# A graph network on one core: messages formed only for nodes that are sent from, and one gate product moved between the two halves of a step

## What was changed

Each node gets a flag that tells whether any edge names it as `dst` (196 indirect stores of 8 bytes a row in stage 1, beside the counting; three of every four `hot_hi` tiles move from POOL to DVE). The ranks take five quantities instead of two, and nodes are put in the order: neither, only `dst`, both, only `src`. All nodes with the flag then lie within one window of 25088 places, so messages are formed for 49 windows of 512 places in the second half, three chunks behind the states, from states loaded back from DRAM. The first half forms no messages, nor does init for the following step. In steps s = 0, 1, 2 `W_hn h` is formed in the first half for all 49 chunks, evacuated by ACT and DVE in turn; step s = 3 keeps every third chunk.

```diff
+                    if i >= FL0:                       # stage 1, POOL
+                        for j in range(done, min(done + FLC, EC)):
+                            pool.indirect_dma_start(flag_tab, ... flag_at[:, j:j + 1] ..., flag[:], ...)
-                    for q in range(EQ):
-                        nc.gpsimd.tensor_scalar(hot_hi[:, i % HR, q, :], iota_w[:], hif[:, j:j + 1], None, ...)
+                    nc.gpsimd.tensor_scalar(hot_hi[:, i % HR, EQ - 1, :], iota_w[:], hif[:, j:j + 1], None, ...)
+                def ones_of_high(i, q):                # stage 1, DVE, q = 0, 1, 2
+                    nc.vector.tensor_scalar(hot_hi[:, i % HR, q, :], iota_w[:], hif[:, j:j + 1], None, ALU.is_equal)
...
+                for q in range(5):                     # ranks, DVE (before: range(2))
+                    dve.wait_ge(s_pe3, 2 * (q + 1))
+                    do(nc.vector.tensor_tensor_scan(upto[:], ones_w[:], ps[h], 0.0, ALU.mult, ALU.add))
+                    st.mark(nc.vector.tensor_copy(total[:, q:q + 1], upto[:, HI - 1:HI]))
+                    do(nc.vector.tensor_tensor(rank[:, q], upto[:], ps[h], ALU.subtract))
+                    do(nc.vector.tensor_tensor(rank[:, q], rank[:, q], ps[h + 1], ALU.add))
...
-                    if i >= 2:                         # init, PE
-                        next_messages(i - 2)
...
-        AHEAD = [(s, i, i // 3) for s in range(FIN1) for i in range(1, HALF, 3)] + [(FIN1, i, i) for i in range(HALF)]
+        AHEAD = [(s, i, i) for s in range(FIN0) for i in range(HALF)] + [
+            (FIN0, i, i // 3) for i in range(1, HALF, 3)] + [(FIN1, i, i) for i in range(HALF)]
...
+                def load_window(s, i):                 # SP
+                    sp.wait_ge(s_hst[b % 2], 16 * hst_n[b])
+                    sp.dma_start(hm[n % 2][:], ht_tab[(s + 1) % 2][:, bass.ds(at[0], CW)]).then_inc(s_ml[n % 2], 16)
...
+                def messages(s, i):                    # PE
+                    for t in range(TPC):
+                        ins = nc.tensor.matmul(psM[:, t, :], hm[n % 2][:, P * t:P * (t + 1)], wmsg[:], ...)
...
-                            if k:                      # PE, first half, each chunk
-                                finish(k - 1)
+                        if s and i == 0:
+                            for j in range(HALF - LAG, HALF):
+                                messages(s - 1, j)
...
-                        if i or s < FIN1:              # PE, second half, each chunk
-                            finish(k - 1)
+                        if s < FIN1 and i >= LAG:
+                            messages(s, i - LAG)
```

More of the change, by code:

```diff
@@ L31 @@
 NACT = EPAD // CW
+FL0, FLC = 5, 5
 LK0 = 120
@@ L109, in build @@
     x2_tab = dram("x2_tab", (NPAD, IDW))
-    ht_tab = dram("ht_tab", (D, NPAD))
+    ht_tab = [dram(f"ht{i}_tab", (D, NPAD)) for i in range(2)]
     hn_tab = dram("hn_tab", (D, EPAD))
-    msg_tab = [dram(f"msg{i}_tab", (NPAD, D)) for i in range(3)]
+    msg0_tab = dram("msg0_tab", (NPAD, D))
+    msg_tab = dram("msg_tab", (EPAD, D))
+    outn_tab = dram("outn_tab", (EPAD, D))
+    flag_tab = dram("flag_tab", (NPAD, 2), I32)
     node_tab = dram("node_tab", (NPAD, 2), I32)
@@ L209, in build @@
             junk = sb("junk", [P, 2, HI], F32, c1)
+            no_flag = sb("no_flag", [P, HI, 2], I32, c1)
+            flag = sb("flag", [P, 2], I32, c1)
+            flag_at = sb("flag_at", [P, EC], I32, c1)
             psT = [pb(f"psT{i}", [P, EQ, P], BF16, c1) for i in range(2)]
@@ L274, in _ @@
                 nc.gpsimd.memset(edge_dst[:], -1).then_inc(s_ms, 1)
+                nc.gpsimd.memset(no_flag[:], 0).then_inc(s_ms, 1)
                 nc.gpsimd.memset(xb[XR][:], 0.0).then_inc(s_ms, 1)
+                nc.gpsimd.memset(flag[:], 1).then_inc(s_ms, 1)
                 pool.wait_ge(s_dig, 1)
+                done = 0
                 for i in range(NCH):
@@ L404, in _ @@
                     ones_of_low(i)
+                    for q in range(EQ - 1):
+                        ones_of_high(i, q)
                 mask(0)
@@ L422, in _ @@
                             ones_of_low(i + 3)
+                        if q and i + 3 < NCH:
+                            ones_of_high(i + 3, q - 1)
                         if q == 1 and i:
@@ L543, in ranks @@
             s_read = stage_sem("rk_read")
-            has = sb("has", [P, HI], F32, c)
+            s_fl = stage_sem("rk_flags")
+            s_quant = stage_sem("rk_quantities")
+            s_taken = stage_sem("rk_taken")
+            s_pay = stage_sem("rk_pay")
+            s_look3 = stage_sem("rk_look")
+            flags = sb("flags", [P, HI, 2], I32, c)
+            quant = sb("rk_quant", [P, 5, HI], F32, c)
+            rank = sb("rk_rank", [P, 5, HI], F32, c)
+            total = sb("rk_total", [P, 5], F32, c)
+            upto = sb("rk_upto", [P, HI], F32, c)
             ones_w = sb("ones_w", [P, HI], F32, c)
-            upto_hi = sb("upto_hi", [P, 2, HI], F32, c)
-            rank = sb("rank", [P, 2, HI], F32, c)
-            late = sb("late", [P, HI], F32, c)
+            place = sb("rk_place", [P, HI], F32, c)
+            other = sb("rk_other", [P, HI], F32, c)
             row_p = sb("row_p", [P, HI], I32, c)
@@ L558, in vector @@
                 st.mark(nc.vector.memset(pay0[:, :, 1], -FAR))
-                st.mark(nc.vector.tensor_scalar(late[:], iota_w[:], float(LO), iota_p[:, 0:1], ALU.mult, ALU.add))
+                st.mark(nc.vector.tensor_scalar(place[:], iota_w[:], float(LO), iota_p[:, 0:1], ALU.mult, ALU.add))
                 st.wait()
[L561 to L569, removed]
@@ L588, in vector @@
[L588 to L592, removed]
+                dve.sem_inc(s_pay, 1)
+                dve.wait_ge(s_fl, 16)
+                do(nc.vector.tensor_copy(other[:], flags[:, :, 0]))
+                st.mark(nc.vector.tensor_tensor(quant[:, 0], cnt_lo[:, 0], other[:], ALU.mult))
@@ new lines, in vector @@
+                dve.sem_inc(s_read, 1)
+                do(nc.vector.tensor_tensor(place[:], place[:], rank[:, 3], ALU.subtract))
+                do(nc.vector.tensor_tensor(place[:], place[:], rank[:, 4], ALU.subtract))
+                st.mark(nc.vector.tensor_scalar(place[:], place[:], total[:, 3:4], None, ALU.add))
+                st.mark(nc.vector.tensor_tensor(other[:], rank[:, 3], rank[:, 2], ALU.subtract))
+                st.mark(nc.vector.tensor_scalar(rank[:, 4], rank[:, 4], total[:, 4:5], float(NPAD),
+                                                ALU.subtract, ALU.add))
@@ new lines, in vector @@
+                st.mark(nc.vector.tensor_scalar(rank[:, 1], rank[:, 1], total[:, 0:1], None, ALU.add))
+                st.mark(nc.vector.tensor_scalar(wstart[:], total[:, 4:5], -1.0, float(EPAD), ALU.mult, ALU.add))
+                st.wait()
+                do(nc.vector.tensor_scalar(other[:], other[:], total[:, 2:3], None, ALU.add))
+                choose(place[:], quant[:, 3], other[:])
+                choose(place[:], quant[:, 2], rank[:, 2])
+                choose(place[:], quant[:, 4], rank[:, 4])
@@ new lines, in vector @@
+                choose(rank[:, 1], quant[:, 2], rank[:, 0])
+                do(nc.vector.tensor_scalar(other[:], place[:], float(EPAD), float(-NPAD), ALU.is_ge, ALU.mult))
+                do(nc.vector.tensor_scalar(place[:], place[:], float(EPAD), None, ALU.add))
+                do(nc.vector.tensor_tensor(place[:], place[:], other[:], ALU.add))
+                st.mark(nc.vector.tensor_copy(node_look[:, :, 0], rank[:, 1]))
+                st.mark(nc.vector.tensor_copy(node_look[:, :, 1], place[:]))
@@ L593, in vector @@
+                st.mark(nc.vector.tensor_copy(node_pos[:], place[:]))
+                st.mark(nc.vector.tensor_scalar(slot_at[:], iota_w[:, 0:NACT], float(CW), wstart[:, 0:1],
+                                                ALU.mult, ALU.add))
+                st.wait()
+                dve.sem_inc(s_look3, 1)
                 table_rows(nc, st, node_pos[:], row_p[:], row_t[:])
             def tensor(pe):
[L596 to L599, removed]
+                pe.wait_ge(s_quant, 1)
@@ L601, in sync @@
+                for q in range(5):
+                    if q >= 2:
+                        pe.wait_ge(s_taken, q - 1)
+                    nc.tensor.matmul(ps[2 * (q % 2)], ones[:], quant[:, q], start=True, stop=True).then_inc(s_pe3, 1)
+                    nc.tensor.matmul(ps[2 * (q % 2) + 1], later[:], quant[:, q], start=True, stop=True
+                                     ).then_inc(s_pe3, 1)
             def sync(sp):
-                sp.wait_ge(s_dv3, 5)
+                sp.dma_start(flags[:], flag_tab.rearrange("(p j) w -> p j w", j=HI)).then_inc(s_fl, 16)
@@ L933, in apply0 @@
             s_dv4 = stage_sem("ap_slots")
-            hb = [sb(f"ap_h{i}", [P, RT, D], F32, c) for i in range(AR)]
+            hb = [t[:].rearrange("p q n -> p (q n)")[:, 0:RT * D].rearrange("p (t f) -> p t f", f=D) for t in spare]
```

(177 more changed lines are left out.)

223 lines of the change are left out of this document (129 added, 94 removed).

## The computation

```python
edge_index = jnp.stack([src, dst])            # row = src, col = dst
...
def step(h, _):
    messages = h[col] @ W_msg.T + b_msg
    agg = jax.ops.segment_sum(messages, row, num_segments=num_nodes)
    gi = agg @ W_ih.T + b_ih
    gh = h @ W_hh.T + b_hh
    i_r, i_z, i_n = jnp.split(gi, 3, axis=-1)
    h_r, h_z, h_n = jnp.split(gh, 3, axis=-1)
    r = jax.nn.sigmoid(i_r + h_r)
    z = jax.nn.sigmoid(i_z + h_z)
    n = jnp.tanh(i_n + r * h_n)
    return (1.0 - z) * n + z * h, None
h, _ = jax.lax.scan(step, x, None, length=5)
```

## The kernel as it stood

| what | us |
|---|---|
| median of 3 runs | 5737.11 |
| the profiled execution: its own time | 5728.17 |
| its span | 5726.4 |
| busy, PE / DVE / ACT / POOL | 3872.5 / 3902.4 / 2505.6 / 3394.5 |
| stage 1, 60 to 340: busy DVE / ACT / POOL of 280 | 230.31 / 222.24 / 218.43 |
| convolution 1, 400 to 690: busy DVE / POOL of 290 | 194.18 / 211.85 |
| init, 2660 to 3010: busy PE / DVE of 350 | 306.37 / 273.35 |
| first product of `agg` with `wih` (PE `r_psI`) of the steps s = 1, 2, 3 | in 3800 to 3840, 4320 to 4360, 4880 to 4920 |
| one DVE pass over 128x512 (`r_m`), mean | 0.691 |

### One profiled run, no edit

How to read it: one execution, slowest core, us unless ns; L and a number is a source line. 1 busy time by engine, 2 the same in 40 slices (tenths; PEclk the granted TensorE clock), 3 DMA queues, 4 the chain that set the end, 5 groups by cost and what they waited for, 6 DMA issues and landing times. The chain is left out here.

```text
span 5726.4 us, 58947 instructions
## 1 busy us (share of the span) xinstructions
PE 3872.5 (68%) x14140; PEld 2144.1 (37%) x14140; DVE 3902.4 (68%) x7616; ACT 2505.6 (44%) x4738; POOL 3394.5 (59%) x3399
## 2 busy tenths in 40 slices
PE   6755447501444750004889999999999988996597
PEld 4432223200222320003665555655565545553343
DVE  7876663587666368875777776876687678762276
ACT  6862222211222221103667744864585467444433
POOL 7857777775777727776547501740272047667766
PEclk9987668755766875557999999999999999997899
DMA  5642226775111687764877744764576367765455
GB/s 181 232 167 98 97 97 233 264 254 197 46 46 46 216 260 215 206 171 143 256 249 236 228 158 145 243 218 143 168 246 203 129 196 246 252 217 168 153 191 163
DMA packets 623120, 1056.09 MB, mean 184 GB/s; under 512 B 103800, under 2 KB 256270, under 8 KB 622780
## 3 DMA queue, kind: packets, MB, share of 16 engines
q1 hardware_dynamic: 508124, 837.53, 44.3%
q0 software_dynamic: 100544, 163.41, 10.0%
q10 hardware_dynamic: 14112, 51.39, 2.2%
HBM read 589.57 MB, written 467.96 MB: 185 GB/s over the span
## 5 line engine op out<-in xcount | busy, mean ns | idle before, releaser
L1753 POOL DMA_INDIRECT r_G<-msg_tab,srow x980 | 927.2, 946 | 1189.9 <-issue 1176.8
L826 PE MATMUL l_ps<-cv_V,cv_cwi 128*128 128x448 f32 x896 | 477.5, 701 | 838.4 <-DVEq L813 838.4
L826 PEld LDWEIGHTS l_ps<-cv_V,cv_cwi 128*128 128x128 f32 x896 | 219.8, 253 | 1096.8 <-issue 577.9
L1133 POOL DMA_INDIRECT x_tab<-a_r,node_pos x392 | 380.6, 971 | 227.3 <-issue 113.1
L1969 DVE TENSOR_TENSOR agg<-r_psS,agg 128x128 f32 x980 | 281.4, 287 | 295.4 <-PE r_psS L1846 223.0
L695 POOL DMA_INDIRECT o_tab<-cv_ob,put_idx x392 | 388.4, 991 | 146.9 <-issue 114.3
L1820 PE MATMUL r_psR<-r_hin,whh 128*128 128x512 f32 x882 | 452.9, 595 | 0.9 <-ACT r_ohn L1903 0.9
L687 POOL DMA_INDIRECT cv_M<-h_tab,gat_src x392 | 374.6, 956 | 119.5 <-issue 119.5
L1785 PEld LDWEIGHTS r_psM<-wmsg,r_hnew 128*128 128x128 f32 x2744 | 362.9, 193 | 171.3 <-issue 131.9
L1846 PE MATMUL r_psS<-r_sel,r_G 128*128 128x128 f32 x1960 | 297.0, 299 | 167.8 <-DMA r_G<-msg_tab,srow 167.1
L1480 PE MATMUL i_psNext<-i_rank,row 128*128 128x196 f32 x2 | 1.0, 613 | 566.4 <-DVEq L1402 566.4
(11 more groups left out here) (271 smaller groups left out, 10099.2 us busy)
## 6 DMA issues: line engine op xcount, KB each, us to landing
r_hin<-ht_tab SPq DMA_DIRECT2D x441, 256.0 KB
msg_tab<-r_m SPq DMA_DIRECT2D x392, 256.0 KB
ht_tab<-r_hnew SPq DMA_DIRECT2D x343, 256.0 KB
o_tab<-o_blank SPq DMA_DIRECT2D x98, 512.0 KB, 4.5
st_h<-h_tab SPq DMA_DIRECT2D x98, 512.0 KB, 3.6
st_o<-o_tab SPq DMA_DIRECT2D x98, 512.0 KB, 4.6
r_oin<-ht_tab SPq DMA_DIRECT2D x113, 256.0 KB, 3.8
hn_tab<-r_ohn SPq DMA_DIRECT2D x113, 256.0 KB
```

Source lines behind the costliest of these rows:

```text
L826: ins = nc.tensor.matmul(psO[:, h, 0:HW], cwi[m][:], V[i % 2][m][:, HW * h:HW * (h + 1)], start=m == 0, stop=m == 3)
L1133: pool.indirect_dma_start(x2_tab, bass.IndirectOffsetOnAxis(ap=node_pos[:, j:j + 1], axis=0), rb[i % RR][:, t, :], None).then_inc(s_out[i ...
L1753: pool.indirect_dma_start(G[g % GR][:, q, :], None, msg_tab[s % 3], bass.IndirectOffsetOnAxis(ap=srow[:, j:j + 1], axis=0)).then_inc(s_g[g ...
```

## Timing with the edit

New time over old: 1.0165, so slower.

The changed kernel takes 5828.37 us (median of 8 runs, 5820.81 to 5834.05) against 5733.41 us for the kernel before in the same runs: a ratio of 1.0165, 95% interval 1.0154 to 1.0176. It is 95 us slower. The profiled execution took 5826.81 us, its span is 5825.0 us.

The account below looks back on a forecast made before the run. PE was taken to bound init and the second halves, POOL's gathers the first halves; 40 + 84 - 32 - 35 - 18 = 39 us saved, about 5700 us, taken as 5705 us, range 5645 to 5770 us.

Parts of the forecast that it names:

- That POOL's gathers pace the first halves whatever else is put there: First halves: 196 gathers at 1.24 us each pass in 242.7 us whatever PE does; losing messages and gaining products buys nothing.
- Second halves, 84 us less: Second halves of s = 0, 1, 2: two of three chunks lose a 0.86 us product, 28 us a step, 84 us.
- the way through DRAM at the step's end 8 us more: Step boundaries: last three windows loaded back, multiplied, evacuated and stored before the next gathers; 8 us at each of four, 32 us.
- Stage 1, 35 us more: Stage 1: POOL at 7.7 us a group, three tiles added to DVE; some 0.7 us a group, 35 us in 49 groups.
- Init, 40 us less: Init: PE drops 49 times 0.89 us of messages, about 44 us, counted as 40 since transfers and gathers lie close behind.
- Ranks, 18 us more: Ahead of the first convolution: the ranks grow by thirty-odd small DVE operations, about 18 us.
- The strongest way to a slower kernel: DVE in stage 1 loses 1.7 us a group (83 us), second halves give at most half of 84 us; near 5790 us.

## Afterwards

### Why the forecast of a faster kernel was wrong

The forecast was 5705 us, some 30 us less than before; 5828.37 us were measured. The main cause of the measured outcome: in the first halves of s = 0, 1, 2 the products `W_hn h`, now formed for every chunk, leave for DRAM through two buffers, and the wait for their stores paces the loop at about 5.7 us a chunk, where the gathers need 5.0 us. That is 105.6 us, more than the whole loss of 95 us. With a third buffer and nothing else changed the kernel takes 5728.29 us, level with the one before (ratio 1.0005, 0.9995 to 1.0014). The second cause is stage 1, after which the first convolution starts 67.7 us later; the ranks take 18.3 us more. Against these stand gains of some 68 us in the second halves and 17.6 us in init.

Point by point:

- **That POOL's gathers pace the first halves whatever else is put there, so that products moved into them cost nothing: this step failed, and it turned the sign.** It was right that the gathers paced the kernel before (254 to 255 us a half) and right that TensorE has room. But a product that moves between halves takes an evacuation, a store and a load along. While only every third chunk was formed ahead, two buffers gave a store about five chunks of time. With one in every chunk, the store of one chunk's part is issued only after the first difference of the next chunk, takes 3.1 to 5.0 us to land (median 3.4 to 3.5), and the next write into the same buffer waits for it, with tanh on ACT or the next difference on DVE behind it. ACT and DVE waited 85 to 91 us in each half for these stores, and in the half of s = 2 not at all with a third buffer. The halves took 286 to 295 us, and 253 to 256 us with a third buffer.
- **Second halves, 84 us less, with the way through DRAM at the step's end 8 us more: right for s = 0, 1, 2.** TensorE bounds them, as forecast; a chunk fell to 5.18 us, and from a step's first product with the aggregated messages to the next step's first gather 20.9, 23.8 and 23.3 us were saved where 20 each were forecast. For s = 3, where no product moved, the forecast was 8 us more, and 1.0 us was measured: there the way through DRAM was priced too high.
- **Stage 1, 35 us more: half the size.** The reckoning was a busy time: POOL at 7.7 us a group, and DVE 82% busy with three more passes. Neither busy time sets the pace: with the tiles moved and no flag stored, POOL waits for DVE 6.2 us and more of each group, and the stage is late by 61.1 us all the same. The stage goes round a loop from DVE's moments to ACT's root, ACT's copy of the counts, TensorE and back to DVE. With the three tiles on DVE, ACT's wait for the moments grew from 0.33 to 1.01 us, TensorE's gap from 1.67 to 2.33 us and a group from 6.91 to 7.58 us, all by some 0.67 us; this cost 30.0 us in 49 groups. After about every second such gap the granted clock also fell to 1.2 GHz, which cost another 31.1 us up to the first convolution: with those tiles on DVE and products repeated inside the gap, the clock's mean came back from 0.90 to 0.98, the first convolution started 31.1 us earlier and the time of the kernel fell from 5785.99 to 5760.24 us. The 196 flag stores can account for 6.5 us. The Trainium skill, "TensorE: Matmul & The Clock Gate", section "HAM oscillation — how this bites in real kernels", describes a loop in which the wait of every round drops the clock again. This trace agrees in part: the mean clock of the stage is lower (0.90 against 0.99), but the wait here is for ACT and not for a DMA, and the clock fell after about every second wait, not after each.
- **Init, 40 us less: too large.** 17.6 us were saved. A chunk became 0.31 us shorter (7.17 to 6.86 us) and not 0.89 us: the dropped products had stood partly in a wait of TensorE for ACT's transposed states, which takes 1.35 us now that they are gone.
- **Ranks, 18 us more: right** (18.3 us; the kernel before with only the tiles moved, its ranks as they were, took 0.35 us more there).
- **The strongest way to a slower kernel, as forecast,** was DVE in stage 1 losing 1.7 us a group, together with second halves that give half of their 84 us, near 5790 us. The first leg came nearly true in size (1.4 us a group), though nearly half of it was the clock; the second did not. The loop through the store was not thought of, so that a slower kernel had a chance of 0.25 owes nothing to the main cause.

What stays open: by how much a root computed later on ACT would shorten stage 1's loop, and whether issuing the store a chunk earlier would do what the third buffer did, were not tried. Why the clock fell after about every second of nearly equal gaps, and not after each, no run shows.

### What to carry to other kernels

Work that moves to another stage takes its evacuation, store and load along: count a buffer's round trip there, from the write over the wait for the issuing queue, the landing, and back to the next write, against the stage's time per chunk, before calling that stage free. Here two buffers made a round trip of about 5.7 us inside a chunk of 5.0 us, and one more buffer was worth 100 us. Where no engine is saturated, look for the loop and not for the busiest engine, and look at what a longer gap on TensorE does to its granted clock.

### What the runs showed of the hardware that was not expected

- TensorE's clock fell to 1.2 GHz for about three microseconds after about every second wait of 2.33 us, in groups of 7.58 us that became 9.24 us where it fell; after waits of 1.67 us in groups of 6.91 us it did not (granted clock 1.00 from 120 to 340 us). A program that did more products in the gap ended 25.8 us sooner (5760.24 against 5785.99 us).
- A store of 256 KB from SBUF to DRAM took 3.1 to 5.0 us from issue to landing, with a median of 3.4 to 3.5 us, in stretches with a DMA share of 0.71 to 0.73; one at the end of a step of the kernel before took 2.46 us. The Trainium skill, "DMA: Bandwidth & Descriptors", section "Anatomy of one DMA — SWDGE (gpsimd) path", fits a DMA of the GpSimd path as 2.0 us plus its bytes at 436 GB/s; an estimate by that page is 2.6 us. The stores of the changed kernel's first halves, issued by SP, took longer, and the measurement decides.
